# Where the second block's tiles, the halves of the first weight chunk and one norm's sums stand in a kernel's opening

### Which function is being tuned?

```python
x = x + 0.5 * ffn(layernorm(x), W_fc, W_proj)      # W_fc 4096x1024, W_proj 1024x4096
x = x + attn(layernorm(x), gamma, Wq, Wkv, Wo)
x = x + 0.5 * ffn(layernorm(x), W_fc, W_proj)

def ffn(x, W_fc, W_proj):
    h = square(relu(einsum('bsd,fd->bsf', x, W_fc)))
    y = einsum('bsf,df->bsd', h, W_proj)
    return spikes(y) / 5                            # 5 thresholded time steps
```

### What does the change do?

The two halves of chunk 0 are issued when tiles 1 and 4 of the first block have landed, where it was tiles 3 and 6. The second block's tiles 0 to 3 are issued when the first half of chunk 0 has landed, and tiles 4 to 7 when the second half has; it was all eight at the second half. FIRST_AT goes from 6 to 11. That moves the second block's CS steps from slots 6 to 12 to slots 11 to 17, FIN from 13 to 18, RST from 16 to 21, and the AP steps from slots 16 to 19 to slots 21 to 24.

```diff
-FIRST_AT = 6
+FIRST_AT = 11
...
                 if kind == "LX":
                     _, ln, tb, dc = step
                     if (ln, tb) == (0, 1) and dc == 0:
+                        E.wait_ge(w_first, 16)
+                    if (ln, tb) == (0, 1) and dc == 4:
                         E.wait_ge(*chunk_in(0))
...
                     if n == 0:
-                        E.wait_ge(x_in["LNX"][3], 16)
+                        E.wait_ge(x_in["LNX"][1], 16)
                         E.dma_start(out=w_slot(0)[:, 0:2, :], in_=dram_pieces(wfc, i)[:, 0:2, :]).then_inc(w_first, 16)
-                        E.wait_ge(x_in["LNX"][6], 16)
+                        E.wait_ge(x_in["LNX"][4], 16)
                         E.dma_start(out=w_slot(0)[:, 2:4, :], in_=dram_pieces(wfc, i)[:, 2:4, :]).then_inc(w_cast[0], 16)
                         continue
```

### Where does the old version spend its time?

How to read it: one execution, slowest core, us unless ns; L and a number is a source line. 1 busy time by engine, 2 the same in 40 slices (tenths; PEclk the granted TensorE clock), 3 DMA queues, 4 the chain that set the end, 5 groups by cost and what they waited for, 6 DMA issues and landing times.

```text
span 1332.6 us, 21974 instructions; the slowest of 8 cores (1324.6 to 1332.6 us)
## 1 busy us (share of the span) xinstructions
PE 1272.6 (95%) x6553; PEld 530.8 (40%) x6553; DVE 690.1 (52%) x1121; ACT 565.0 (42%) x797; POOL 195.0 (15%) x216
## 2 busy tenths in 40 slices
PE   5999999989999999898989999999999999999997
PEld 2444444434444333343434333333333333444443
DVE  3422488664322357559564444565577333475246
ACT  2433302033377555512233666555456787211300
POOL 0000111131032132213020010111021100100000
PEclk8999999999999999999999999999999999999999
DMA  8589697632645476496744111323534222467463
GB/s 175 92 159 222 140 212 190 141 121 83 126 128 134 80 224 198 146 251 193 199 133 127 33 64 36 116 73 125 168 92 146 72 96 68 159 202 235 159 170 115
DMA packets 96191, 186.60 MB, mean 140 GB/s; under 512 B 5456, under 2 KB 5840, under 8 KB 96080
## 3 DMA queue, kind: packets, MB, share of 16 engines
q1 hardware_dynamic: 83072, 159.67, 39.9%
q0 software_dynamic: 13008, 25.53, 12.2%
HBM read 166.40 MB, written 44.04 MB: 158 GB/s over the span
## 4 chain that ended last, share of the span: by engine, by line
PE 81%; DVE 7%; DMA 4%; issue 3%; ACT 2%; DVEq 2%; SPq 0%; POOL 0%; ACTq 0%; POOLq 0%
PE g L799 29%; PE g L812 28%; PE sp L893 5%; PE oa L912 5%; PE g L935 4%; PE g L838 4%; PE ob L923 2%; DMA WR<-wfc 2%; ACT PT L1200 1%; PE ob L783 1%; DVE XN L988 1%; DVE AO L979 1%; DMA AO<-xin 1%; DMA WR<-fc 1%; DVE ACC L1018 1%
## 5 line engine op out<-in xcount | busy, mean ns | idle before, releaser
L799 PE MATMUL g<-XN,WR 128*128 128x512 bf16 x2048 | 469.1, 381 | 9.8 <-DVE H L994 3.9
L812 PE MATMUL g<-H,WR 128*128 128x512 bf16 x2048 | 471.0, 381 | 4.0 <-DVE H L998 3.9
L1200 ACT ACTIVATE PT<-sp,NCB 128x1024 bf16<-128x1024 f32 (+1 forms) x320 | 297.8, 982 | 188.3 <-PE sp L895 188.0
L799 PEld LDWEIGHTS g<-XN,WR 128*128 128x128 bf16 x2048 | 193.4, 98 | 263.3 <-issue 46.6
L812 PEld LDWEIGHTS g<-H,WR 128*128 128x128 bf16 x2048 | 195.1, 98 | 253.4 <-issue 30.3
L998 DVE TENSOR_TENSOR H<-H 128x512 bf16<-128x512 bf16 x256 | 115.3, 452 | 315.1 <-ACT H L1160 311.9
L1160 ACT ACTIVATE H<-g 128x512 bf16<-128x512 f32 x224 | 133.3, 596 | 234.0 <-PE g L799 233.8
L1338 POOL TENSOR_TENSOR PT<-PT,CST 128x256 bf16<-128x256 bf16 x128 | 94.9, 754 | 540.8 <-ACT PT L1200 537.7
L1095 DVE TENSOR_TENSOR PT<-PT 128x1024 bf16<-128x1024 bf16 (+1 forms) x121 | 81.2, 687 | 32.4 <-PE oa L914 25.3
L893 PE MATMUL sp<-QS,KT 64*128 64x512 bf16 (+1 forms) x320 | 88.3, 350 | 2.1 <-issue 0.2
L895 PE MATMUL sp<-QS,KT 64*128 64x512 bf16 (+1 forms) x320 | 88.6, 350 | 0.0
(11 more groups left out here) (98 smaller groups left out, 875.7 us busy)
## 6 DMA issues: line engine op xcount, KB each, us to landing
WR<-wp SPq DMA_DIRECT2D x40, 1024.0 KB, 7.2
WR<-fc SPq DMA_DIRECT2D x28, 1024.0 KB, 6.2
WR<-wfc POOLq DMA_DIRECT2D x11, 1024.0 KB, 12.1
fc<-WR SPq DMA_DIRECT2D x8, 1024.0 KB, 14.3
WR<-wpj POOLq DMA_DIRECT2D x8, 1024.0 KB, 14.5
wp<-WR SPq DMA_DIRECT2D x8, 1024.0 KB, 10.6
x2d<-LNX SPq DMA_DIRECT2D x32, 256.0 KB, 7.0
LNX<-x1d SPq DMA_DIRECT2D x32, 256.0 KB, 7.0
```

The source lines that it names most:

```text
L799: mm = E.matmul(bank[:], w_tile(n, fc_col(fc, dc)), xn_t(tb, dc), start=(dc == 0), stop=(dc == DC - 1))
L812: mm = E.matmul(bank[:], w_tile(n, fc * 128), h_t(tb, fc), start=(fc == 0), stop=(fc == FCN - 1))
L1200: E.activation(p_both(u, o, 512 - o), s_both(u, o), AF.Exp, bias=NCB[:, tb * 8 + pc:tb * 8 + pc + 1]).then_inc(a_ex, 1)
```

### How long did it take before?

| | |
|---|---|
| median of 3 runs | 1335.6 us |
| the profiled execution's own time | 1334.12 us |
| its span, slowest core | 1332.6 us (cores 1324.6 to 1332.6) |
| TensorE matmuls busy | 1272.6 us (95%) |
| VectorE busy | 690.1 us (52%) |
| ScalarE busy | 565.0 us (42%) |
| mean granted TensorE clock, slowest core | 0.989 |
| chain that ended last: TensorE | 81% |

### What did the forecast say?

The prediction took the DMA engines to bound the opening, the first 60 us, and TensorE to set the pace after. Slot 16 starting 5 us earlier, less 2.7 us waiting for subtractions, gave a 2.3 us gain: 1333.3 us, range 1329.5 to 1337.3.

### Did it help?

The edit hardly moved the run time (+0.3%).

The changed kernel took 1338.81 us (median of 20 runs) against 1335.51 us for the kernel before (median of 20 runs). The ratio is 1.003, 95% interval 1.0017 to 1.0042: slower by 0.3%, and outside the range that was forecast. Whatever the kernel, a few executions run slower, with one die or both at a lower clock; every ratio leaves them out, and so does every median from here on (1338.01 us against 1335.05 us, of 17 runs each).

The account below looks back on a forecast made before the run.

Parts of the forecast that it names:

- TensorE has slots 6 to 10 to work on while the tiles come.: In the opening, TensorE works 0.92 us of the 8 us from 24 to 32; slots 6 to 10 would give it work.
- Chunk 2 lands near 41.5 and slot 16 starts 5 us earlier.: In the opening, four tiles leave well before 21.83, so chunk 2 leaves earlier; slot 16 had started at 46.44.
- The subtractions cost 2.7 us.: At slot 24, subtractions needing some 5.5 us start about 1.7 us before it; TensorE waits about 2.7 us for the last.
- The case named for the slower side: In the opening, chunk 2 only 1 us earlier, subtractions cost 3.5 us: 1338 us; slower by over 0.2% had chance 0.17.
- The first block's tiles: At the first block's start, chunk 0's earlier half slows these tiles by perhaps 2 us, hidden behind chunk 2.

### Why was the prediction wrong?

The prediction gave 1333.3 us (1329.5 to 1337.3) and a gain of 2.3 us; the time was 1338.81 us against 1335.51 us. It summed two terms: the new issue order starts slot 16, the first that needs the third weight chunk (chunk 2), 5 us earlier, and moving the second block's norm five slots later makes TensorE wait 2.7 us for the norm's last subtraction. Both terms failed as parts of the kernel's time. The first was credited to the issue order, which by itself gained about 1 us and not 5. The second was priced at 2.7 us, and the shift alone cost 4.8 us. It left out what the pauses do to TensorE's clock: it fell to the 1.2 GHz level twice, at 4.0 us in all on the latest core, a term that the sum put at nothing.

**The main cause.** The five-slot shift of the norm costs more than the issue order gives. The shift alone, with every DMA issue as before, took 1338.46 us, and the issue order alone, with the norm at its old slots, took 1332.42 us, against 1333.67 us for the kernel before in the same set of runs: 4.8 us lost, and 1.2 us gained, which is not clear of zero. The trace shows what the loss is made of. On the core that finished its opening last, the opening (to the end of slot 31, the second block's eighth) ends 66.88 - 63.43 = 3.45 us later:

| term on the latest core | us |
|---|---|
| slot 16 starts at 44.90, where it started at 48.91 | -4.0 |
| three matmuls of the norm's sums now stand behind slot 16's start (3 x 0.2157) | +0.65 |
| 1.2 GHz behind the 5.11 us wait for chunk 2 | +2.3 |
| slots 24 and 25 wait for their subtractions | +2.9 |
| 1.2 GHz again behind that wait | +1.7 |
| sum | +3.5 |

The first clock term: seven matmuls from 44.90 to 47.84 take 2.94 us in place of 1.51, and the next 29 intervals 7.09 us in place of 6.25. The second: from the eighth matmul of slots 24 and 25 (59.08) to the end of the opening the core takes 7.80 us, where a core that kept its clock takes 6.11. With chunk 2 there at the same time (44.84) but the norm at its old slots, the latest core ended its opening at 59.36, 7.5 us earlier: the last four terms.

The table compares one execution of each kernel, and its first term isn't the issue order's work. With the shift alone slot 16 started at 44.63 on the latest core, as early as in the changed kernel. In the kernel before that core stood behind the second block's tiles and sums, in two waits of 5.88 and 4.18 us, and its slots 6 and 7 then ran at the 1.2 GHz level; how much of the 4.0 us is a mere difference between executions is open.

**"TensorE has slots 6 to 10 to work on while the tiles come."** True, and the time shows no gain from it. TensorE worked through slots 0 to 15 sooner and then waited 2.85 us for chunk 1 and 5.11 us for chunk 2. Work brought forward into a wait only helps if the next supply is there; here slot 16 then went by chunk 2, at 44.90, and with the norm at its old slots it started no later, at 44.84. The clock term comes from here: the prediction counted the chunk's landing as a start time alone and not the idle time that its own extra work would open ahead of it.

**"Chunk 2 lands near 41.5 and slot 16 starts 5 us earlier."** Not borne out. On the latest core slot 16 started at 44.90 and not at 41.5, and the 4.0 us that this is earlier can't be credited to the issue order. On the mean of the eight cores chunk 2 was issued at 31.46 us in the changed kernel and at 31.58 with the shift alone and the old issue order, though the tiles it goes with left 3.6 us earlier in the changed kernel. The baseline was wrong too: the core read for the prediction waited 0.25 us for chunk 2 and started slot 16 at 46.44, and six of the eight cores didn't wait there at all. The latest core was another one, held by the tiles, at 48.91. Measured from 46.44 the gain is 1.5 us.

**"The subtractions cost 2.7 us."** The wait was there, 2.86 us on the latest core. Slot 24 began at 54.71, the eighth matmul from there could have started at 56.22 and started at 59.08. That the size agrees is in part luck. By the prediction's own numbers, 5.5 us of subtractions begun 1.7 us ahead of slot 24 for a matmul due 1.5 us into it, the wait is 2.3 us and not 2.7; the subtractions took 6.24 us, from 52.69 to 58.93, and began 2.0 us ahead. With the subtractions right behind the mean, two to five slots earlier, the wait was 1.2 us, the clock stayed up behind it on all eight cores and the kernel took 1335.38 us: 0.15% over the kernel before, where the changed kernel is 0.3% over it.

**The case named for the slower side.** It was chunk 2 only one microsecond earlier and 3.5 us for the subtractions, 1338 us in all. Its total was near, but its terms were not those of the latest core: slot 16 came 4.0 us earlier and the subtractions cost 2.9 us, and the 4.0 us of the clock, which it didn't have, made up the difference. So its total came near by luck. What it said of chunk 2, that the full DMA engines hold it, is nearer to the runs than the forecast was.

**The first block's tiles.** The early half of the first chunk was to slow them by perhaps 2 us. The first product starts at 20.69 on the latest core and started at 19.21 before, on the mean of the cores at 19.84 and 18.80, and that start is hidden behind the wait for chunk 2.

### What carries over to other kernels?

Time each half of a change alone before you add up the halves: here the half that was to gain 5 us gained about one. Before you put work into an engine's idle stretch, find what it waits for after that work: if the next supply comes no sooner, the pause only moves, and a long pause right in front of dense matmuls costs the clock as well as the time. Consumers of a norm want its last step well ahead of them; eight subtractions of 0.62 us can't be hidden when they begin 2 us before the first of their matmuls. And in a program on all cores, read the stretch on the core that is last there, since the core of the profile's page may be bound by something else.

### What did the runs show of the hardware?

A pause of 5.11 us dropped TensorE's granted clock to 0.50 (1.2 GHz): seven matmuls of 512 columns then start 0.42 us apart (2.94 us from 44.90 to 47.84), against 0.2157 us at 2.4 GHz. The other cores of the changed kernel paused less ahead of slot 16. After 3.33 us (core 2) the clock was down at once, after 2.23 and 2.30 us (cores 4 and 6) it fell some matmuls later, 30 matmuls taking 7.74 and 8.47 us where 6.78 is usual, and after 2.49 us (core 3) and 0.91 to 1.78 us (cores 1, 5, 7) it stayed up. The halting pace through slots 24 and 25, a matmul every 0.60 us and more for 3.3 us, was followed by the same drop on three of eight cores (0, 2, 3) and not on the others, and in the kernel with the shift alone on five. With a wait of at most 1.2 us in that place it came on none of eight. So a string of short waits was followed by 1.5 to 1.7 us more than the waits themselves, and not on every core; why on some cores only is open. The Trainium skill, in "TensorE: Matmul & The Clock Gate", Part 1, says that the clock has two states, 1.2 GHz when idle and 2.4 GHz when busy; the granted clocks here show the same two levels, and the lower one lasts into the busy stretch: 0.50 from 44 to 49, with TensorE busy for 4.10 of the 5 us.

The cores come in pairs, one early and one late in the opening: after the change 66.88 and 59.70, 66.48 and 60.91, 63.92 and 56.85, 64.20 and 56.93 on cores 0 to 7, a gap of 5.6 to 7.3 us, where it was 3.3 to 6.0 before. Which one is late isn't fixed (core 3 before, core 2 after). In both profiles the later core of each pair at the mark is also the one that ends later, so a gain on the early one alone doesn't shorten the kernel. With chunk 2 issued at the first tile the gaps were 0.1 to 1.8 us. The Trainium skill, "HBM Reference", in its opening section, says that the memory is shared between NeuronCore pairs. The marks fit that; no run here isolates the cause.

The second block's tiles were issued at 17.24 on the latest core and at 22.15 on the one of before, and chunk 2, which goes with the fourth tile, left at 32.35 and 36.22: 4.9 us earlier at the issue, 3.9 us at the landing. That isn't the issue order's gain, for with the old order and the later norm chunk 2 left at 32.36 on the latest core, behind tiles issued at 20.62. Between these two kernels the mean over the cores moved by 3.6 us at the tiles' issue and by 0.1 us at the fourth tile's landing. When chunk 2 was issued with the first tile, the eighth tile came 6.3 us later on the mean of the cores (40.40 against 34.14). While the DMA engines are full (busy shares of 0.98 to 1.06 from 24 to 32 us and from 40 to 49 us on the latest core), an earlier issue bought no earlier landing here, except for one transfer at the price of another.
